# First layer's start and end reordered: constants and roots, two banks for batch 0's stack, fewer sends and clears ahead of the experts

## What was changed

- Batch 0's stack pieces use two PSUM banks in turn (7 and 6) instead of bank 7 alone, so a transposition waits for the copy before the last one.
- The order of batch 0's preparation on all engines: both context conversions come ahead of the first stack copies; the copy S3 is moved ahead of other work in ScalarE's step 0.
- GpSimd takes batch 0's root after 13 or 14 constants instead of 3, and batch 1's after all of them, instead of after 8.
- TensorE's first scores for the exponentials come ahead of the third pair's scores for the maxima.
- At the end of the last batch four instead of six sends stand ahead of GpSimd's root, and six instead of four among the gating's steps. Four instead of six of the last batch's sends are in the layer's block; the other twelve are in the experts' block.
- SyncE issues four instead of eight clears in the layer's block, and the other four after the loads of the experts' tiles 0 to 3.
- The ternary weights' sums of absolute values move ahead of the last batch's side work on ScalarE, their matmul and the five VectorE instructions on them into that side work.

```diff
-SENT = 6
+SENT = 4
...
-ORDER_PREP0 = ["ln", "xn", "q0", "q1", "S0", "S2", "c0", "c1", "S4", "S6", "S1", "S3", "S5", "S7"]
+ORDER_PREP0 = ["ln", "xn", "q0", "q1", "c0", "c1", "S0", "S2", "S4", "S6", "S1", "S3", "S5", "S7"]
...
-START0 = dict(pe={0: ["<S1", "S3", "S5", "S7"]}, act={0: ["<S1", "S3"], 1: ["<S5", "<S7"]}, dve={})
+START0 = dict(pe={0: ["<S1", "S3", "S5", "S7"]}, act={0: ["<S1", "<S3"], 1: ["<S5", "<S7"]}, dve={})
...
+    def stack_bank(self, n, k):
+        return self.pFirst if n == 0 and BANKS_SEQ.index(k) % 2 else self.pK
...
-        if at > 0:
+        if b.n == 0:
+            if at > 1:
+                pe.wait_ge(*self.copied(0, BANKS_SEQ[at - 2]))
+        elif at > 0:
             pe.wait_ge(*self.copied(b.n, BANKS_SEQ[at - 1]))
-        elif b.n > 0:
+        else:
             pe.wait_ge(*self.copied(b.n - 1, BANKS_SEQ[-1]))
-        o = self.pK[:, :].bitcast(F16)
+        o = self.stack_bank(b.n, k)[:, :].bitcast(F16)
...
-            for e in range(CLEAR):
+            for e in range(CLEAR // 2):
                 plan.clear(sp, shared, e)
...
             assert n[0] == ID_CONST
-            pool_prep0(pool, Batch(0, 0, 0), "ln")
...
             assert n[0] == A_CONST
-            pool_prep0(pool, Batch(1, 1, 0), "ln")
...
             assert n[0] == B_CONST
+            pool_prep0(pool, Batch(0, 0, 0), "ln")
             identity(id32)
...
             assert n[0] == N_CONST, n[0]
+            pool_prep0(pool, Batch(1, 1, 0), "ln")
...
-            for n in (1, 2, 3, 4, 5, 6):
+            for n in (1, 2, 3, 4):
                 pool.wait_ge(dve_post, marks + n)
                 send_next()
             for piece in last_pieces("pool"):
...
-            for n in (12, 14, 16, 18):
+            for n in (11, 12, 13, 14, 16, 18):
                 pool.wait_ge(dve_post, marks + n)
                 send_next()
...
-            for piece in last_pieces("act"):
-                act_post0(act, Batch(B - 1, 1, (B - 1) // 2), piece)
             act.wait_ge(plan.tern_in, 16)
             for c in range(HC):
                 nc.scalar.activation(proj.ternary[:, c * H : (c + 1) * H], stage[:, c * H : (c + 1) * H], ACT.Abs,
                                      accum_out=plan.absum[:, c : c + 1]).then_inc(plan.abs_made, 1)
+            for piece in last_pieces("act"):
+                act_post0(act, Batch(B - 1, 1, (B - 1) // 2), piece)
...
             for piece in last_pieces("dve"):
                 dve_post0(dve, end, piece, post)
+                if piece == "n1":
+                    ternary_scale()
             tables(dve)
-            ternary_scale()
...
-            at.pe_max_scores(pe, b0, 2)
             pe.wait_ge(consts, B_CONST)
             at.pe_scores(pe, b0, 0)
+            at.pe_max_scores(pe, b0, 2)
             pe.wait_ge(consts, N_CONST)
...
             for piece in last_pieces("pe"):
                 pe_post0(pe, end, piece)
+                if piece == "o3":
+                    pe.wait_ge(plan.abs_made, HC)
+                    nc.tensor.matmul(bank[7][:, 0:HC], shared.ones32[:, :], plan.absum[:, :], start=True, stop=True).then_inc(plan.abs_ps, 1)
...
-            pe.wait_ge(plan.abs_made, HC)
-            nc.tensor.matmul(bank[7][:, 0:HC], shared.ones32[:, :], plan.absum[:, :], start=True, stop=True).then_inc(plan.abs_ps, 1)
...
             for t in range(4):
                 first_rows(t)
                 load(Tile(t, t, 0))
+            for e in range(CLEAR // 2, CLEAR):
+                plan.clear(sp, shared, e)
```

More of the change, by code:

```diff
@@ L444, in __init__ @@
         self.id16, self.idb, self.maskb, self.maskT, self.sel, self.ones32 = id16, idb, maskb, maskT, sel, ones32
-        self.pA, self.pB, self.pO, self.pK = bank[0:2], bank[2:4], bank[4:6], bank[7]
+        self.pA, self.pB, self.pO, self.pK, self.pFirst = bank[0:2], bank[2:4], bank[4:6], bank[7], bank[6]
         self.parts = sb(tag + "parts", [P, 2 * QT, NH, 4, D], F16)
@@ L503, in stack_piece @@
         return (self.stack[:, b.par, j // QT, 8 * half : 8 * half + 8, (j % QT) * P : (j % QT + 1) * P],
-                self.pK[:, :].bitcast(F16).rearrange("p (h q) -> p h q", h=8))
+                self.stack_bank(b.n, k)[:, :].bitcast(F16).rearrange("p (h q) -> p h q", h=8))
     def act_stack(self, act, b, k):
```

## The program it belongs to

```python
x = x + tanh(g_xattn[0]) * attention(layernorm(x), ctx, ctx)          # 16 heads of 32, causal
h = layernorm(x); probs = softmax(h @ gate_w)                         # 32 experts
w, sel = top_k(probs, 8); w = w / sum(w)
slot = where(pos < C, se * C + pos, E * C)                            # C = 2 * T * 8 / 32 rows of an expert
xg = x_pad[t_slot]                                                    # rows gathered by expert
y = (silu(xg @ w_gate[e]) * (xg @ w_up[e])) @ w_down[e]
x = x + tanh(g_ffn[0]) * scatter_add(w_slot * y)
# second layer: attention with two key sets, then x @ ternary(weight) + bias,
# with scale = mean(abs(weight))
```

## Where the time went without the edit

| | |
|---|---|
| time, median of 3 runs | 1501.31 us (1496.55 to 1502.76) |
| profiled execution: its own time / its span | 1500.9 us / 1498.9 us |
| TensorE busy | 1300.8 us (87%) |
| VectorE / ScalarE / GpSimd busy | 63% / 60% / 35% |
| stretch 0 to 50 us: TensorE busy | 23.6 us, granted clock 0.77 in 40 to 50 |
| stretch 70 to 250 us: TensorE busy | 170.0 of 180 us |
| stretch 280 to 310 us: TensorE busy | 7.8 of 30 us, granted clock 0.50 |
| stretch 310 to 350 us: TensorE busy | 28.2 of 40 us, DMA engines busy 73 to 95% |
| stretch 350 to 380 us: TensorE busy | 29.8 of 30 us |

### One profiled run, no edit

One profiled execution on the slowest core, in us unless ns is written; L12 is line 12 of the kernel. 1 busy time (PEld: TensorE's weight loads), 2 busy tenths in 40 slices (PEclk: granted clock), 3 DMA queues, 4 the chain that ended last, 5 costly groups with the idle time before them and its releaser, 6 DMA issues.

```text
span 1498.9 us, 39171 instructions
## 1 busy us (share of the span) xinstructions
PE 1300.8 (87%) x11501; PEld 837.5 (56%) x11502; DVE 940.8 (63%) x2347; ACT 894.4 (60%) x1845; POOL 520.0 (35%) x537
## 2 busy tenths in 40 slices
PE   3899999559999999999999998477989889899884
PEld 2677777335556666656666664245555555555552
DVE  4599897555555556655555522356777677776853
ACT  3777776335656656656666665236766756667561
POOL 2026565653334333420000003565554444540000
PEclk9999999679999999999999999698999999999997
DMA  3035454587888676866667446666564554641000
GB/s 101 30 117 222 178 186 161 198 312 267 305 294 281 213 242 216 272 196 228 214 215 250 150 146 168 94 107 98 84 104 60 99 87 77 106 74 34 15 4 25
DMA packets 96135, 233.47 MB, mean 156 GB/s; under 512 B 11808, under 2 KB 11808, under 8 KB 91424
## 3 DMA queue, kind: packets, MB, share of 16 engines
q0 software_dynamic: 33712, 113.79, 30.6%
q1 hardware_dynamic: 62320, 118.34, 23.8%
HBM read 140.84 MB, written 91.24 MB: 155 GB/s over the span
## 4 chain that ended last, share of the span: by engine, by line
PE 39%; issue 10%; DMA 10%; DVE 9%; SPq 4%; POOL 3%; ACT 3%; DVEq 1%; POOLq 0%; ACTq 0%
PE bank L1607 15%; PE bank L1631 8%; PE bank L1844 6%; DMA xs<-y_tiles,slot_ix 6%; PE bank L1595 3%; DMA x_slots<-blank 2%; PE bank L304 2%; POOL xs L708 2%; PE bank L324 1%; PE bank L1850 1%; PE bank L1618 1%; DVE l_nmax L371 1%; SPq L1459 1%; SPq L778 1%; PE bank L286 1%
## 5 line engine op out<-in xcount | busy, mean ns | idle before, releaser
L1607 PE MATMUL bank<-wh,xT 128*128 x1280 | 339.9, 328 | 8.1 <-DVE hp L1722 6.9
L708 POOL DMA_INDIRECT xs<-y_tiles,slot_ix x120 | 192.8, 1607 | 237.0 <-DMA y_tiles<-ysb 99.8
L1607 PE MATMUL bank<-wl,xT 128*128 x640 | 209.5, 327 | 0.0
L1712 DVE SCALAR_TENSOR_TENSOR hv<-bank,sg 128x192 f32<-128x192 f32 x160 | 57.1, 357 | 219.1 <-ACT sg L1666 178.8
L1681 ACT ACTIVATE ysb<-bank,xg 128x512 f32<-128x512 f32 x160 | 110.0, 687 | 119.4 <-PE bank L1631 119.4
L1607 PEld LDWEIGHTS bank<-wh,xT 128*128 128x128 f16 x1280 | 125.2, 98 | 85.4 <-issue 15.1
L1660 ACT ACTIVATE xT<-bank 128x1024 f16<-128x1024 f16 x160 | 162.7, 1017 | 14.0 <-PE bank L1595 13.7
L1631 PE MATMUL bank<-wh,hT 128*128 x480 | 156.2, 380 | 1.4 <-issue 1.1
L1844 PE MATMUL bank<-w_hi,halfT 128*128 128x512 f16 x384 | 125.1, 387 | 19.6 <-DVE accb L1961 17.8
L974 POOL DMA_INDIRECT x_slots<-room,slot_ix x112 | 113.5, 1013 | 62.2 <-ACT l_probsT L609 30.0
L1502 POOL DMA_DIRECT2D raw<-in_experts_dram x30 | 16.8, 560 | 336.5 <-DVE wl L1738 336.2
(11 more groups left out here) (282 smaller groups left out, 3020.8 us busy)
## 6 DMA issues: line engine op xcount, KB each, us to landing
xg<-x_slots SPq DMA_DIRECT2D x160, 272.0 KB, 2.8
y_tiles<-ysb SPq DMA_DIRECT2D x160, 256.0 KB, 2.6
raw<-in_experts_dram POOLq DMA_DIRECT2D x30, 1280.0 KB, 7.6
x_slots<-blank SPq DMA_DIRECT2D x33, 272.0 KB, 4.0
xs<-in_x_dram SPq DMA_DIRECT2D x8, 512.0 KB, 6.1
cbuf<-in_ctx_dram SPq DMA_DIRECT2D x8, 512.0 KB, 4.4
stage<-in_mats_dram POOLq DMA_DIRECT2D x4, 1024.0 KB, 8.2
room<-in_ctx_dram SPq DMA_DIRECT2D x8, 512.0 KB, 5.2
```

The lines of the kernel that those rows point to most:

```text
L708: return nc.gpsimd.indirect_dma_start(to, None, self.y_tiles[0 : (MT + 1 - k) * P, :], ix, compute_op=ALU.add)
L1607: last = nc.tensor.matmul(bGU[t.place % 2][:, 0:GU], xT[:, t.place % 2, xo + c * P : xo + (c + 1) * P], wp[:, bass.ds(w, 1), c * GU : (c + ...
```

## A guess before measuring

The prediction placed the effect in two short stretches where TensorE waits, at the start and the layer's end: 1501.3 - 5.5 (start) + 1 (end's net loss) = about 1497 us. It predicted 1496.5 us, range 1489 to 1502.

## Measured

About level: a run takes 0.46% less time than it did.

| | before | after |
|---|---|---|
| time, median of 7 runs each | 1501.31 us (1496.55 to 1504.99) | 1494.78 us (1489.39 to 1498.85) |
| ratio of the times | | 0.9954, 95% interval 0.9935 to 0.9973 |
| profiled execution: its own time / its span | 1500.9 / 1498.9 us | 1498.85 / 1496.7 us |

The kernel is 6.5 us faster (1501.31 - 1494.78), by the interval 4.1 to 9.8 us. The profiled execution is the slowest of the seven, so its span is only 2.2 us shorter; the trace shows where the stages moved, the timed runs say what it is worth.

A forecast was written before the change was run, and what follows sets the result against it.

The forecast's parts named there:

- Time saved at the start passes through the attention: Attention, between the two stretches where TensorE waits: TensorE is nearly always busy, so the start's saving should reach the end.
- The first scores come 4.6 us earlier, as four conversions and then four copies nearly without gaps: Batch 0's start: ScalarE's conversions run 11.1 to 15.1, two-bank copies end at about 19.5, saving 4.6 us.
- Another 1 us from the second half of the copies; 5.5 us in all: Batch 0's start: second half of stack copies and earlier first scores add about 1 us, for 5.5 us counted.
- Two sends fewer ahead of the root give 2.3 us, and the block ends at about 303 for an unchanged start: Layer's end: GpSimd's root 2.3 us earlier, SyncE's four clears 5.3 us, end about 303, experts start 5 us sooner.
- The four late clears cost 5 to 9 us in the loads of tiles 4 to 8, so the end nets a loss of 1 us: Experts' first tiles: clears delay the fifth load while DMA is crowded; the end nets 1 us lost, give or take 3.
- The way to a slower kernel, a fifth load that slips by more than 10 us, and later clears with it: Experts' first tiles: late clears land slowly, fifth load and later clear groups slip, 1505 us; slower by over 0.5%: chance 0.04.

## Afterwards

### Why the prediction was right, and where a step of it was not

The prediction was 1496.5 us, 1489 to 1502; measured were 1494.78 us against 1501.31 before. It gave 0.66 to a change within 0.5% and 0.30 to more; the ratio of 0.9954 is just within, and its interval (0.9935 to 0.9973) reaches over that line.

The main cause of the outcome is that batch 0's stack pieces (the transposed queries and context) go from TensorE to ScalarE through two PSUM banks instead of one, together with the new order around them. With the start's part alone (two banks, the context's conversions ahead of the first copies, and the constants, roots and first scores in their new order) the kernel took 1494.86 us against 1501.05 (ratio 0.9962, 0.9944 to 0.9980), and with everything of the change but the second bank it took 1501.97 us (ratio 1.0009, 0.9994 to 1.0023). The end's part alone (fewer sends ahead of the root, four of eight clears behind the first loads, the ternary sums earlier) took 1501.37 us against 1501.05 (ratio 1.0007, 0.9991 to 1.0023), so nothing that can be measured.

- **Time saved at the start passes through the attention.** Right. In the whole change the lead at batch 0's first output is 4.2 us, and 4.2 us at the attention's last one; with the start alone 5.4 and 5.5 us.
- **The first scores come 4.6 us earlier, as four conversions and then four copies nearly without gaps.** Right: 19.30 against 24.22, 4.9 us, with the copies in two pairs of 1.9 us.
- **Another 1 us from the second half of the copies; 5.5 us in all.** Right in size, but the path was not the one named, and that part is luck. The fifth pair's scores, which wait for all eight copies, came 5.8 us earlier (35.98 against 41.80). The prediction took the first scores as what counts and the second half as a small addition. With one bank the first scores were still 1.5 us early and the attention ended 0.4 us late: behind them ScalarE makes two copies, converts the next batch's rows for 2 us and makes the last two copies, and through one bank this ended at nearly the old time (fifth pair at 41.47). Two banks alone, with the old order, gave 3.5 us at the attention's end. That TensorE then runs at half clock for a while, and for how long, was not in the sum: it took 1.6 of the 5.8 us in the profiled whole change and 0.1 with the start alone (estimates, worked out in the last section).
- **Two sends fewer ahead of the root give 2.3 us, and the block ends at about 303 for an unchanged start.** Right: with the end alone the root was taken at 280.74 instead of 283.13 and the block ended at 302.55 instead of 308.51. SyncE's four clears took 4.0 to 4.1 us where 5.3 were put; they weren't what ended the block.
- **The four late clears cost 5 to 9 us in the loads of tiles 4 to 8, so the end nets a loss of 1 us.** The mechanism was right, and so was the size, if it is counted to the eleventh tile (tile 10): from the block's end to there the lead fell by 6.6 us in the whole change (10.3 to 3.7) and by 8.0 us with the end alone (6.0 to -2.0). The prediction's own terms, 5 us gained and 5 to 9 lost, make a loss of 0 to 4 us; it put 1. What it didn't have is how deep the stall goes before part of it comes back. From the fourth tile to the fifth the lead of the whole change fell from 7.8 us to -5.3 us, 13 us. Of these, 8.6 us are the later issue, as the fifth load follows the fourth after 11.4 us instead of 2.8 (5.15 us of clears, and the wait until the last of them landed), and 3.7 us the slower landing, 8.04 us instead of 4.31, behind 2.3 MB that GpSimd had just ordered. The later tiles landed in that wait, and TensorE then ran from 330 to 367 us without a pause, where the kernel before stood 1.83 us and 3.46 us for its seventh and ninth tile. With all eight clears put back ahead, TensorE's wait for the fifth tile vanished, but the time was no better (1497.54 us against 1501.05, ratio 0.9969, 0.9944 to 0.9994). That the late clears cause the wait is shown; that they cost time is not.
- **The way to a slower kernel, a fifth load that slips by more than 10 us, and later clears with it.** With the end alone the fifth tile was in fact 10.6 us behind, but the later loads didn't slip with it: the ninth was issued 2.9 us later than before.

The sum was 5.5 us gained and 1 lost, 4.5 us; measured were 6.5 us, 4.1 to 9.8.

### What to carry to other kernels

Where two engines hand one buffer back and forth, the chain is the sum of both (here 2.2 us a piece); with a second buffer, here a bank that happened to be free at the start, two copies ran back to back (1.9 us for both), and the earlier order was worth something only once that was done (2.0 us with it, nothing without). Look for the last wait that collects all pieces (here the fifth pair's scores), not for the first instruction that starts early. At a seam between stages, work taken out ahead of the barrier and put behind it in front of the first loads brings the barrier forward and the stall back: look for the first tile whose load stands behind it, and follow the lead well past it before calling it gain or loss (here 13 us lost in one tile and 9 of them back by the eleventh; and a lead of 7.0 against 3.7 us there was 4.9 against 4.0 far behind).

### What the runs showed of the hardware

The same start gave 4.2 us at the attention's end in one trace and 5.5 us in two others. The difference is TensorE's clock after the 3.71 us wait that ends near 36 us. Busy times and granted clock from the fifth pair's scores on, of the whole change, the start alone and the kernel before (columns as above):

```profile
36.00:42.00 6.00, 6.00 (x51) 4.42 (x52) 2.05 (x4) 2.08 (x4) 0.00 (x0) 0.50 0.00 0
42.10:50.00 7.90, 7.61 (x121) 5.76 (x119) 4.69 (x14) 6.55 (x11) 0.00 (x0) 1.00 0.01 3
```

```profile
36.30:39.30 3.00, 3.00 (x27) 1.71 (x28) 1.09 (x2) 1.07 (x2) 0.00 (x0) 0.50 0.00 0
39.40:50.00 10.60, 10.08 (x154) 7.86 (x152) 6.83 (x18) 8.36 (x15) 0.00 (x0) 1.00 0.01 2
```

```profile
41.80:44.60 2.80, 2.80 (x26) 1.53 (x27) 1.09 (x2) 1.12 (x2) 0.00 (x0) 0.50 0.00 0
44.70:50.00 5.30, 5.01 (x78) 4.07 (x80) 2.16 (x7) 3.90 (x8) 0.00 (x0) 1.00 0.00 2
```

TensorE was busy throughout the first row of each, at 0.50 of full speed (1.2 GHz): for 6.1 us from the fifth pair's scores on in the whole change (35.98 to 42.1), 3.1 us with the start alone (36.25 to 39.4) and 2.9 us in the kernel before (41.80 to 44.7). At 1.00 (2.4 GHz) the same work would take about half as long, so against the kernel before the slow clock cost an estimated 1.6 us in the one and 0.1 us in the other. That is what became of the leads from the fifth pair's scores (5.8 and 5.6 us) to batch 0's output (4.2 and 5.4 us), and it stayed to the end of the attention. Why the clock came back later in the one execution, with the same instructions ahead, the traces don't show. The Trainium skill, "TensorE: Matmul & The Clock Gate", section "What's actually happening", names 1.2 GHz as the state after idling and 2.4 GHz as the busy one; both levels are in these traces.

A lead that one trace shows in a crowded DMA stretch isn't yet time saved: the whole change with all eight clears ahead was 7.0 us ahead at tile 10, 4.9 at tile 150, and 3.5 us faster than the kernel before by its median.
